# The copy of a batch's sums out of PSUM moves from ScalarE's order into VectorE's, and the query parts become 832 columns wide

## The chip, the cores and the metric

The kernel runs on one core of a Trainium2 chip. The metric is the device time of one execution in microseconds (us), first instruction to last, with what the launch adds around it. The engines are named as in the profile: PE is TensorE's matmul and PEld its weight load, DVE is VectorE, ACT is ScalarE, POOL is GpSimd, SP is SyncE, and SPq is SP's queue of DMA issues.

## What is computed

One layer of graph attention over 3327 nodes with 128 "dimensions" of 8 heads each, added to its input. `d` below runs over the 128 dimensions, and for each of them a full 3327 x 3327 softmax is taken:

```python
h = jnp.maximum(_layernorm(x, axis=-1), 0.0)            # x: 3327 x 128
q = (h @ Wq.T).reshape(d, n, 8); k, v likewise          # d = 128, n = 3327
a = jnp.einsum('dnh,dmh->dnm', q, k) * scale
a = a + adj + adj                                       # adj: 3327 x 3327
a = jax.nn.softmax(a, axis=2)
out = jnp.einsum('dnm,dmh->dnh', a, v)
x = x + out.reshape(n, 8 * d) @ Wo.T
```

Two numbers set the scale: 128 softmaxes over 3327 x 3327 scores are 1.4 billion exponentials, and each score also wants one addition (its bias from `adj`) and two passes through PE.

## The kernel before

`prepare` (norm, projections) and `project` (the last product) are short; `attend` is the kernel, and only it is touched.

**Parts and batches.** The 3327 queries are cut into 4 parts (`PARTS`). All parts have one width, `W` = 834 columns; they start 831 columns apart (`STEP`), so neighbours overlap by 3 columns, which are computed twice. For a part, the transposed bias (`bias`, 26 tiles of 128 keys x 834 queries) is first built on the chip: `adj` is loaded in 7 blocks of rows (`RT`; the last has 66), VectorE takes each row's maximum (L731) and subtracts it (L734), PE transposes (L657), ScalarE copies to `bias` (L760 to L762). Then the part runs 128 batches, one for each `d`, two in a loop step (`pair`, `b` = 0 or 1).

**A batch.** It goes over 26 tiles of 128 keys, `t` = 0 to 25. PE writes a tile's 128 x 834 scores into PSUM (`score`, L679); there are three places for them (`SLOTS`; tile 25 skips one, so that it shares its place with tile 23, and so does tile 5 with tile 2, tile 8 with tile 5). A tile then goes one of two ways:

- 20 tiles are *direct* ("d"): VectorE adds the bias and writes to SBUF (`xd`, L749), and ScalarE takes the exponential of three of them at once, in place (L800, 2502 columns). These groups are called G0 (tiles 0, 1, 2), G1 (4, 5, 6), G2 (8, 9, 10), G3 (12, 13, 14), G4 (16, 17, 18), G5 (20, 21, 22) and G6 (24 and 25, two tiles).
- 6 tiles are *factored* ("g": 3, 7, 11, 15, 19, 23): ScalarE takes the exponential straight out of PSUM (L806), and GpSimd multiplies by the bias's exponential (L829). They are called g3 to g23.

ScalarE's order in a batch is g3, G0, g7, G1, g11, G2, g15, G3, g19, G4, g23, G5, G6. PE then multiplies each tile's weights with the values and sums over the batch (`weigh`, L700) into one of two places in PSUM (`acc`, by `b`); it scores 9 tiles ahead of what it weighs (`AHEAD`).

**The sums' copy.** When a batch's 26 tiles are summed, somebody must copy 105 x 209 numbers from `acc` to `attended` in SBUF, and SP stores them to memory (`store`, L613). In the kernel before this is `take` on ScalarE (L789). It stands not behind its own batch but in the next one, in front of the unit with number 7, which is G3: `if n == 7 and previous is not None: take(*previous)`. The last batch's copy of a part follows the part's loop.

**Order.** Every engine runs its own instructions in the order written, and waits on counters: `scored`, `biased`, `exped`, `factored`, `weighed` (one step for a tile or unit), `acc_free` (one for a copy), `out_stored`. VectorE's instruction for a tile waits for `scored` and for the `weighed` that frees its buffer; PE's `score` waits until the tile that had the place in PSUM before has been read (`biased` or `exped`).

Of the kernel before, what the change touches and what calls it, by code (L numbers as in the profile page):

```python
# [6 lines left out]
N = 3327  # L7
D = 128
H = 8
P = 128  # L10
NT = (N + P - 1) // P
# [1 line left out]
LAST = N - (NT - 1) * P  # L13
FLAT = NPAD * P
PARTS = 4
STEP = N // PARTS
W = N - (PARTS - 1) * STEP
RT = (W + P - 1) // P
RLAST = W - (RT - 1) * P
CH = 4  # L20
QR = P // CH
CHS = [W * c // CH for c in range(CH + 1)]
CHW = max(CHS[c + 1] - CHS[c] for c in range(CH))
# [391 lines left out]
class Path:  # L415


    def __init__(self, name, factored):
        self.name = name
        self.factored = factored  # L420
        self.kind = ["g" if factored and t % 4 == 3 else "d" for t in range(NT)]

        self.skip = NT - 1
        assert (NT + 1) % SLOTS == 0
        self.nd, self.ng = self.kind.count("d"), self.kind.count("g")

        self.order = sorted(range(NT), key=lambda t: t + (2 if self.kind[t] == "g" else 0))

        self.group, self.ring = (3, RING) if factored else (2, 2)
        direct = [t for t in range(NT) if self.kind[t] == "d"]  # L430
        self.full = self.nd // self.group

        self.ahead = 9 if factored else 4
        assert 2 * self.full % self.ring == 0
        self.groups = [tuple(direct[n:n + self.group]) for n in range(0, self.nd, self.group)]

        self.exps = sorted(self.groups + [(t,) for t in range(NT) if self.kind[t] == "g"],
                           key=lambda unit: unit[-1] - (1.5 if self.kind[unit[0]] == "g" else 0))
        self.ne = len(self.exps)
# [89 lines left out]
def attention_programs(nc, sem, path, adj, qk_d, shift_d, v_d, o_d, bias, nat, keys, queries, values, xd, xg,  # L529
# [27 lines left out]
    def load_adjacency(sp, part, tiles):  # L557
        for j in tiles:
            if j in (2, 3):

                sp.wait_ge(weighed, part * (D * NT) + CREDIT)
            elif j >= 4:

                sp.wait_ge(turned, part * (RT * NG) + (j - 3) * NG + START)
            else:
                sp.wait_ge(turned, part * (RT * NG) + START)
            sp.dma_start(nat[j % 4][0:rows_of[j], :],
                         adj[bass.ds(part * STEP + j * P, rows_of[j]), :]).then_inc(nat_loaded[j % 4], 16)

    def load_batch(sp, d, part, b, loaded, shifted=True):  # L570

        for s in range(SPLIT):
            r = SPLIT + s * SPLIT * H
            sp.dma_start(keys[b][r:r + SPLIT * H, :], qk_d[:, 1, :, bass.ds(d * N, NPAD)]).then_inc(loaded, 16)
            sp.dma_start(queries[b][r:r + SPLIT * H, :],
                         qk_d[s, 0, :, bass.ds(d * N + part * STEP, W)].unsqueeze(0).to_broadcast([SPLIT, H, W])
                         ).then_inc(loaded, 16)
        if shifted:
            sp.dma_start(queries[b][0:SPLIT, :], shift_d[:, bass.ds(d * N + part * STEP, W)]).then_inc(loaded, 16)

    BATCH_DMAS = 2 * SPLIT + 1

    def sync(sp):

        for s, credit in ((scored, CREDIT), (weighed, CREDIT)):
            sp.sem_inc(s, credit)
        for s in (*acc_free, *out_stored, turned, biased, factored):
            sp.sem_inc(s, START)
        sp.sem_inc(copied, NG)
        if not path.factored:  # L590
            for s in (m_scored, m_added, m_run, m_stored):
                sp.sem_inc(s, START)

        def attend_part(part, last=False):

            def load(pair, b):
                d = pair * 2 + b
                done = (part * D + d) * NT

                sp.wait_ge(scored, done - NT + CREDIT)  # L600

                sp.wait_ge(weighed, done - NT + CREDIT)
                load_batch(sp, d, part, b, qk_loaded[b])

                first = P * VROW - d * (VROW - NT * VC)
                sp.dma_start(values[b][:, :], value_band(v_d, first)).then_inc(v_loaded[b], 16)

            def store(pair, b):
                d = pair * 2 + b
                sp.wait_ge(acc_free[b], part * HALF + pair + 2)  # L610
                for c in range(CH):
                    w = CHS[c + 1] - CHS[c]
                    sp.dma_start(o_d[:, bass.ds(d * N + part * STEP + CHS[c], w)],  # L613
                                 attended[b][32 * c:32 * c + VC, 0:w]).then_inc(out_stored[b], 16)

            load_adjacency(sp, part, range(2, 4))
            if not path.factored:
                load_adjacency(sp, part, range(4, RT))
                find_maxima_sync(sp, part)
            for b in range(2):  # L620
                load(0, b)
            if path.factored:
                load_adjacency(sp, part, range(4, RT))
            with sp.Fori(1, HALF) as pair:
                for b in range(2):
                    load(pair, b)
                    store(pair - 1, b)
            if not last:
                load_adjacency(sp, part + 1, range(2))
            for b in range(2):  # L630
                store(HALF - 1, b)

        load_adjacency(sp, 0, range(2))
        with sp.Fori(0, PARTS - 1) as part:
            attend_part(part)
        attend_part(PARTS - 1, last=True)
        for b in range(2):
            sp.wait_ge(out_stored[b], 16 * CH * HALF * PARTS + START)

    def tensor(pe):  # L640
        with pe.Fori(0, PARTS) as part:
# [2 lines left out]
            for b in range(2):  # L644
                pe.wait_ge(acc_free[b], part * HALF + 1)
            for j in range(RT):
                rows = rows_of[j]
                tile = part * RT + j
                if path.factored:
                    pe.wait_ge(nat_exp, tile + 1)  # L650
                pe.wait_ge(nat_ready, tile + 1)
                for k, (t0, n) in enumerate(GROUPS):

                    pe.wait_ge(copied, tile * NG + k + 1)
                    for t in range(t0, t0 + n):
                        cols = min(P, N - t * P)
                        last = nc.tensor.transpose(group_bank(k)[0:cols, P * (t - t0):P * (t - t0) + rows],  # L657
                                                   nat[j % 4][0:rows, t * P:t * P + cols], ident[0:rows, 0:rows])
                    last.then_inc(turned, 1)
            if not path.factored:  # L660
                find_maxima_tensor(pe, part)
# [60 lines left out]
    def vector(dve):  # L722
        amax = small[:, 0:4]
        with dve.Fori(0, PARTS) as part:
# [10 lines left out]
                                        ALU.subtract, ALU.mult).then_inc(nat_ready, 1)  # L735
            if not path.factored:
                find_maxima_vector(dve, part)
            with dve.Fori(0, HALF) as pair:

                dve.wait_ge(copied, (part + 1) * (NG * RT) + NG)  # L740
                for b in range(2):
                    before = part * D + pair * 2 + b
                    for t in range(NT):
                        if path.kind[t] != "d":
                            continue
                        dve.wait_ge(scored, before * NT + t + 1 + CREDIT)

                        dve.wait_ge(weighed, before * NT + path.weighed_since(b, t) + CREDIT)
                        nc.vector.tensor_tensor(xd[:, path.buffer(b, t), :], scores[:, path.slot(t), 0:W], bias[:, t, :],  # L749
                                                ALU.add).then_inc(biased, 1)  # L750

    def group_bank(k):
        return banks[:, k, :] if k < 6 else acc[:, k - 6, :]
# [10 lines left out]
    def scalar(act):  # L764
# [5 lines left out]
        with act.Fori(0, PARTS) as part:  # L770
# [11 lines left out]
                    copy_groups(part, j - 1)  # L782
            copy_groups(part, RT - 1)

            def take(pair, b):

                act.wait_ge(weighed, (part * D + pair * 2 + b + 1) * NT + CREDIT)
                act.wait_ge(out_stored[b], (part * HALF + pair) * (16 * CH) + START)
                nc.scalar.copy(attended[b][0:96 + VC, :], acc[0:96 + VC, b, 0:CHW]).then_inc(acc_free[b], 1)  # L789

            def batch(pair, b, previous):
                before = part * D + pair * 2 + b
                for n, unit in enumerate(path.exps):
                    if n == 7 and previous is not None:
                        take(*previous)
                    first, last = path.buffer(b, unit[0]), path.buffer(b, unit[-1])
                    if path.kind[unit[0]] == "d":
                        act.wait_ge(biased, before * nd + path.before(unit[-1], "d") + 1 + START)
# [6 lines left out]
                        act.wait_ge(weighed, before * NT + path.weighed_since(b, t) + CREDIT)  # L805
                        nc.scalar.activation(xg[:, first, :], scores[:, path.slot(t), 0:W], ACT.Exp).then_inc(exped, 1)  # L806

            batch(0, 0, None)
            batch(0, 1, (0, 0))
            with act.Fori(1, HALF) as pair:  # L810
                batch(pair, 0, (pair - 1, 1))
                batch(pair, 1, (pair, 0))
            take(HALF - 1, 1)

    def gpsimd(pool):
        if not path.factored:
# [24 lines left out]
    def find_maxima_sync(sp, part):  # L841
        with sp.Fori(0, D) as d:
# [4 lines left out]
            sp.wait_ge(m_scored, seen * NT + START)  # L847
            load_batch(sp, d, part, 0, m_loaded, shifted=False)
            sp.wait_ge(m_ready, seen + 1)
            at = d * N + part * STEP  # L850
            sp.dma_start(shift_d[:, bass.ds(at, (RT - 1) * P)].rearrange("s (r n) -> r s n", n=P),
                         cpiece[0:RT - 1]).then_inc(m_stored, 16)
            sp.dma_start(shift_d[:, bass.ds(at + (RT - 1) * P, RLAST)].unsqueeze(0),
# [243 lines left out]
```

## Time and profile before

| | us |
|---|---|
| median of 3 runs (10764.63 to 10767.64) | 10767.48 |
| the profiled execution's own time | 10767.71 |
| its span, first to last instruction | 10765.9 |
| PE busy | 10242.4 (95%) |
| VectorE busy | 10236.5 (95%) |
| ScalarE busy | 10255.0 (95%) |
| GpSimd busy | 5904.6 (55%) |
| DMA, mean rate | 49 GB/s |

The profiled execution is an ordinary one: its time is that of the timed runs. The three big engines are each busy for 95% of the span, so the busy shares alone don't tell which one the others wait for. Two cautions go with them. A matmul's busy time is modelled, and neighbouring instructions overlap: the record of an instruction on VectorE or ScalarE begins before that of the one ahead of it has ended. What an instruction takes from its engine is therefore the distance from its start to the next one's start, not its length; in this text that distance is called the instruction's *pitch*.

### The profile page before, as it was taken

To read this page: it belongs to the slowest core of one execution; us is meant where nothing else is said; L and a number is where in the kernel's file an instruction comes from. 1 tells how busy PE (TensorE), PEld (TensorE's weight loads), DVE (VectorE), ACT (ScalarE), POOL (GpSimd) and SP (SyncE) were. 2 spreads that over 40 slices of the span, in tenths; PEclk is the share of its full clock that TensorE was granted. 3 is DMA by queue.
4 is the path that set the end of the run, shared out by engine and by line. 5 is a ranking of instruction groups with operands and counts; after the bars stand their busy time and mean duration, and the time that the engine had idled before them with its cause. 6 is when DMAs were issued, how large, how long until landed. Compare 5 with 4: busy or idle time off the path is not lost. (4 is left out here: it accounts for less than half of the span.)

```text
span 10765.9 us, 531572 instructions
## 1 busy us (share of the span) xinstructions
PE 10242.4 (95%) x215026; PEld 5684.4 (53%) x215026; DVE 10236.5 (95%) x10586; ACT 10255.0 (95%) x7639; POOL 5904.6 (55%) x3135
## 2 busy tenths in 40 slices
PE   6699999999899999999989999999998999999998
PEld 3355555555555555555545555555554555555555
DVE  8799999999899999999989999999998999999997
ACT  5699999999899999999989999999998999999996
POOL 4355555555455555555545555555554555555553
PEclk9799999999999999999999999999999999999999
DMA  8211111111211111111121111111111111111113
GB/s 266 99 39 39 38 37 39 39 38 38 75 34 39 37 39 39 39 37 39 39 70 38 38 39 39 38 38 39 39 52 57 38 39 39 37 38 39 39 37 92
DMA packets 326837, 532.07 MB, mean 49 GB/s; under 512 B 40015, under 2 KB 282198, under 8 KB 319958
## 3 DMA queue, kind: packets, MB, share of 16 engines
q1 hardware_dynamic: 326750, 530.76, 14.9%
q8 instruction: 72, 1.18, 0.0%
q14 instruction: 15, 0.12, 0.0%
HBM read 437.70 MB, written 92.91 MB: 49 GB/s over the span
## 5 line engine op out<-in xcount | busy, mean ns | idle before, releaser
L749 DVE TENSOR_TENSOR arena<-scores,arena 128x834 f32<-128x834 f32 x10240 | 9771.1, 1019 | 304.8 <-PE scores L679 245.2
L829 POOL TENSOR_TENSOR arena<-arena 128x834 f32<-128x834 f32 x3072 | 5786.8, 1884 | 4587.8 <-ACT arena L806 4587.8
L800 ACT ACTIVATE arena<-arena 128x2502 f32<-128x2502 f32 (+1 forms) x3584 | 7829.9, 2204 | 85.7 <-DVE arena L749 85.3
L679 PE MATMUL scores<-queries,keys 75*32 75x512 bf16 (+1 forms) x106496 | 7137.9, 341 | 134.8 <-ACT arena L806 107.5
L700 PE MATMUL acc<-arena,values 128*9 128x209 f32 (+1 forms) x106496 | 7116.8, 339 | 53.1 <-ACT arena L800 2.3
L679 PEld LDWEIGHTS scores<-queries,keys 75*32 75x32 bf16 x106496 | 2726.1, 96 | 2497.7 <-DVE arena L749 777.0
L700 PEld LDWEIGHTS acc<-arena,values 128*9 128x9 f32 x106496 | 2688.5, 90 | 2158.1 <-ACT arena L800 608.5
L806 ACT ACTIVATE arena<-scores 128x834 f32<-128x834 f32 x3072 | 2657.0, 865 | 23.5 <-PE scores L679 23.0
L657 PE MATMUL scores<-ident,nat 128*128 128x128 f32 x384 | 64.0, 341 | 179.2 <-ACT arena L760 91.3
L234 POOL TENSOR_TENSOR arena<-nat,arena 128x1024 bf16<-128x1024 f32 x52 | 110.8, 2131 | 144.2 <-ACT arena L316 144.1
L789 ACT COPY attended_sb<-acc 105x209 f32<-105x209 f32 x512 | 174.4, 341 | 5.8 <-PE acc L700 5.8
L657 PEld LDWEIGHTS scores<-ident,nat 128*128 128x128 f32 x384 | 57.3, 178 | 184.9 <-ACT arena L760 93.4
L731 DVE TENSOR_REDUCE small<-nat 128x1 f32<-128x3327 f32 x16 | 57.8, 3613 | 87.9 <-DMA nat<-in_adj 87.9
L270 PE MATMUL scores<-arena 128*128 128x512 f32 x208 | 103.7, 623 | 34.9 <-DVE nat L375 34.3
L776 ACT ACTIVATE nat<-nat 128x768 f32<-128x768 f32 x16 | 13.5, 844 | 123.2 <-DVE nat L734 123.2
L316 ACT CAST arena<-nat 128x1024 bf16<-128x1024 f32 x52 | 54.5, 1048 | 55.1 <-DVE nat L375 54.9
L380 DVE TENSOR_REDUCE arena<-nat 128x128 f32<-128x1024 f32 x52 | 100.2, 1927 | 0.0
L1045 ACT COPY arena<-scores 128x1024 f32<-128x1024 f32 x26 | 26.3, 1013 | 70.4 <-PE scores L1012 70.4
L270 PEld LDWEIGHTS scores<-arena 128*128 128x128 f32 x208 | 36.3, 194 | 86.7 <-issue 86.6
L760 ACT COPY arena<-scores 128x512 f32<-128x512 f32 (+1 forms) x168 | 79.4, 579 | 0.0
L276 PE MATMUL scores<-arena 128*128 128x128 f32 x416 | 53.2, 281 | 23.3 <-DVE arena L384 23.3
L375 DVE SCALAR_TENSOR_TENSOR nat<-scores,arena 128x1024 f32<-128x1024 f32 x52 | 63.4, 1219 | 9.6 <-ACT nat L313 9.6
(79 smaller groups left out, 758.8 us busy)
## 6 DMA issues: line engine op xcount, KB each, us to landing
keys<-qk_pieces SPq DMA_DIRECT2D x1536, 156.0 KB
queries<-qk_pieces SPq DMA_DIRECT2D x1536, 39.1 KB
values<-values SPq DMA_DIRECT2D x512, 117.0 KB, 4.9
qk_pieces<-arena SPq DMA_DIRECT2D x13, 3072.0 KB, 15.0
values<-arena SPq DMA_DIRECT2D x26, 1152.0 KB, 7.1
nat<-in_adj SPq DMA_DIRECT2D x16, 1663.5 KB, 17.3
attended<-attended_sb SPq DMA_DIRECT2D x1024, 7.3 KB
attended<-attended_sb SPq DMA_DIRECT2D x1024, 7.3 KB
```

Of the source, the lines that this page charges most:

```text
L234: nc.gpsimd.tensor_tensor(pieces[b][:, 2, m, :, a, :], by_feature(rest[2 * a + m]), pieces[b][:, 1, m, :, a, :], ALU.subtract).then_inc(th ...
L270: last = nc.tensor.matmul(banks[:, 2 * m + s, :], h_t[a], w_t[m][:, 4 * s:4 * s + 4, :].rearrange("p h g -> p (h g)"), start=True, stop=True)
L380: nc.vector.reduce_sum(norm[b][:, m, a, :], square[m].rearrange("p (h g) -> p g h", g=P), axis=AX.X).then_inc(normed[m], 1)
L657: last = nc.tensor.transpose(group_bank(k)[0:cols, P * (t - t0):P * (t - t0) + rows], nat[j % 4][0:rows, t * P:t * P + cols], ident[0:rows ...
L679: last = nc.tensor.matmul(scores[QR * c:QR * (c + 1), path.slot(t), a:a + w], keys[b][:, t * P + QR * c:t * P + QR * (c + 1)], queries[b][ ...
L700: last = nc.tensor.matmul(acc[32 * c:32 * c + VC, b, 0:w], values[b][:, t * VC:(t + 1) * VC], e[:, CHS[c]:CHS[c + 1]], start=(k == 0), sto ...
L749: nc.vector.tensor_tensor(xd[:, path.buffer(b, t), :], scores[:, path.slot(t), 0:W], bias[:, t, :], ALU.add).then_inc(biased, 1)
L760: return copy(bias[:, t0:t0 + n, j * P:j * P + rows], bank[:, 0:n, 0:rows])
L789: nc.scalar.copy(attended[b][0:96 + VC, :], acc[0:96 + VC, b, 0:CHW]).then_inc(acc_free[b], 1)
L800: nc.scalar.activation(e, e, ACT.Exp).then_inc(exped, 1)
L806: nc.scalar.activation(xg[:, first, :], scores[:, path.slot(t), 0:W], ACT.Exp).then_inc(exped, 1)
L829: nc.gpsimd.tensor_tensor(e[:, :], e[:, :], bias[:, t, :], ALU.mult).then_inc(factored, 1)
```

## The change

`take` moves from the function of ScalarE to that of VectorE, as a `tensor_copy`. On VectorE it stands in the next batch in front of the direct tile with number `take_at` = 9, which is tile 12. (There is also a general path, not taken with this data, that has a 7.) VectorE's first pair of batches is written out ahead of its loop, and ScalarE's no longer is. The parts become 832 columns wide: three of them start 832 columns apart, and the last starts at 2495, one column before the end of the third. A batch's sums are now 4 x 208 columns. The last block of a part's `adj` has 64 rows, and is transposed as if it had 96. SP's loop over the parts is written out four times, since the starts are now constants of the program.

```diff
-STEP = N // PARTS
-W = N - (PARTS - 1) * STEP
+W = (N + PARTS - 1) // PARTS
+STARTS = [min(part * W, N - W) for part in range(PARTS)]
...
+        self.take_at = 9 if factored else 7
...
-        with sp.Fori(0, PARTS - 1) as part:
+        for part in range(PARTS):
             attend_part(part)
-        attend_part(PARTS - 1, last=True)
...
-                rows = rows_of[j]
+                turned_rows = max(rows_of[j], 96)
...
-            with dve.Fori(0, HALF) as pair:
-
-                dve.wait_ge(copied, (part + 1) * (NG * RT) + NG)
-                for b in range(2):
-                    before = part * D + pair * 2 + b
-                    for t in range(NT):
-                        if path.kind[t] != "d":
-                            continue
-                        dve.wait_ge(scored, before * NT + t + 1 + CREDIT)
...
+            def take(pair, b):
+
+                dve.wait_ge(weighed, (part * D + pair * 2 + b + 1) * NT + CREDIT)
+                dve.wait_ge(out_stored[b], (part * HALF + pair) * (16 * CH) + START)
+                nc.vector.tensor_copy(attended[b][0:96 + VC, :], acc[0:96 + VC, b, 0:CHW]).then_inc(acc_free[b], 1)
+
+            def batch(pair, b, previous):
+                before = part * D + pair * 2 + b
+                direct = [t for t in range(NT) if path.kind[t] == "d"]
+                for n, t in enumerate(direct):
+                    if n == path.take_at and previous is not None:
+                        take(*previous)
+                    dve.wait_ge(scored, before * NT + t + 1 + CREDIT)
...
+            dve.wait_ge(copied, (part + 1) * (NG * RT) + NG)
+            batch(0, 0, None)
+            batch(0, 1, (0, 0))
+            with dve.Fori(1, HALF) as pair:
+                batch(pair, 0, (pair - 1, 1))
+                batch(pair, 1, (pair, 0))
+            take(HALF - 1, 1)
...
-            def take(pair, b):
-
-                act.wait_ge(weighed, (part * D + pair * 2 + b + 1) * NT + CREDIT)
-                act.wait_ge(out_stored[b], (part * HALF + pair) * (16 * CH) + START)
-                nc.scalar.copy(attended[b][0:96 + VC, :], acc[0:96 + VC, b, 0:CHW]).then_inc(acc_free[b], 1)
-
-            def batch(pair, b, previous):
+            def batch(pair, b):
                 before = part * D + pair * 2 + b
-                for n, unit in enumerate(path.exps):
-                    if n == 7 and previous is not None:
-                        take(*previous)
+                for unit in path.exps:
...
-            batch(0, 0, None)
-            batch(0, 1, (0, 0))
-            with act.Fori(1, HALF) as pair:
-                batch(pair, 0, (pair - 1, 1))
-                batch(pair, 1, (pair, 0))
-            take(HALF - 1, 1)
+            with act.Fori(0, HALF) as pair:
+                for b in range(2):
+                    batch(pair, b)
```

ScalarE's queue in the middle of a batch before, from g15 over the copy to G3 (`arena<-scores` is a factored tile, `arena<-arena` a group; register and wait instructions stand between, and what a wait waits for stands in brackets):

```order
L803 REGISTER_ALU
L805 REGISTER_ALU [waits fast_scored]
L806 ACTIVATE arena<-scores 128x834 [waits fast_weighed]
L787 REGISTER_ALU
L788 ISA [waits fast_weighed]
L789 COPY attended_sb<-acc 105x209 [waits fast_out_stored0]
L798 REGISTER_ALU
L800 ACTIVATE arena<-arena 128x2502 [waits fast_biased]
```

The same place of ScalarE's queue now:

```order
L809 REGISTER_ALU
L811 REGISTER_ALU [waits fast_scored]
L812 ACTIVATE arena<-scores 128x832 [waits fast_weighed]
L804 REGISTER_ALU
L806 ACTIVATE arena<-arena 128x2496 [waits fast_biased]
```

G3 now follows g15 directly; the copy with its two waits and its register instruction is gone.

VectorE's queue in the middle of a batch before, tile 10 and tile 12:

```order
L746 REGISTER_ALU
L748 REGISTER_ALU [waits fast_scored]
L749 TENSOR_TENSOR arena<-scores,arena 128x834 [waits fast_weighed]
L746 REGISTER_ALU
L749 TENSOR_TENSOR arena<-scores,arena 128x834 [waits fast_weighed,fast_scored]
```

The same place of VectorE's queue now:

```order
L752 REGISTER_ALU
L754 REGISTER_ALU [waits fast_scored]
L755 TENSOR_TENSOR arena<-scores,arena 128x832 [waits fast_weighed]
L742 REGISTER_ALU
L743 ISA [waits fast_weighed]
L744 COPY attended_sb<-acc 105x208 [waits fast_out_stored0]
L752 REGISTER_ALU
L755 TENSOR_TENSOR arena<-scores,arena 128x832 [waits fast_weighed,fast_scored]
```

Between tile 10 and tile 12 there are now the copy, its two waits and one more register instruction.

## Rows read from the trace of the kernel before

**Rows 1.** The page's part 1: busy time, share of the span, instructions by engine.

```profile
PE 10242.4 (95%) x215026; PEld 5684.4 (53%) x215026; DVE 10236.5 (95%) x10586; ACT 10255.0 (95%) x7639; POOL 5904.6 (55%) x3135
```

**Rows 2.** Busy time by windows: two neighbouring batches, each from copy to copy.

```profile
core 0: us, PE busy (x) PEld busy (x) DVE busy (x) ACT busy (x) POOL busy (x), PEclk, DMA share, GB/s
4004.02:4023.62 19.60, 19.24 (x420) 10.59 (x416) 19.08 (x21) 19.43 (x16) 11.29 (x6) 1.00 0.12 39
4023.62:4043.23 19.61, 19.26 (x420) 10.52 (x416) 19.08 (x21) 19.44 (x16) 11.32 (x6) 1.00 0.12 38
```

**Rows 3.** ScalarE's timeline, one batch: start, length, engine, line, tile, count, [idle before, releaser].

```profile
4009.34 0.88 ACT L806 ACTIVATE arena<-scores 128x834 f32<-128x834 f32 x1
...
4014.82 2.29 ACT L800 ACTIVATE arena<-arena 128x2502 f32<-128x2502 f32 x1 [0.17 <-DVE arena L749]
...
4022.87 0.86 ACT L806 ACTIVATE arena<-scores 128x834 f32<-128x834 f32 x1
4023.61 0.34 ACT L789 COPY attended_sb<-acc 105x209 f32<-105x209 f32 x1
4023.82 2.32 ACT L800 ACTIVATE arena<-arena 128x2502 f32<-128x2502 f32 x1
...
4028.94 0.89 ACT L806 ACTIVATE arena<-scores 128x834 f32<-128x834 f32 x1
```

**Rows 4.** PE's timeline, the same batch: scores of tile 25, then of 5 and 8.

```profile
4010.28 0.54 PE L679 MATMUL scores<-queries,keys 75*32 75x512 bf16 x8 [0.21 <-ACT arena L806]
...
4014.84 0.54 PE L679 MATMUL scores<-queries,keys 75*32 75x512 bf16 x8
...
4016.97 0.53 PE L679 MATMUL scores<-queries,keys 75*32 75x512 bf16 x8
4017.33 0.53 PE L700 MATMUL acc<-arena,values 128*9 128x208 f32 x8
```

**Rows 5.** VectorE's timeline, the same batch: tile 24, then tiles 25, 0, 1, 2.

```profile
4009.75 1.03 DVE L749 TENSOR_TENSOR arena<-scores,arena 128x834 f32<-128x834 f32 x1 [0.23 <-PE scores L679]
4010.96 3.83 DVE L749 TENSOR_TENSOR arena<-scores,arena 128x834 f32<-128x834 f32 x4 [0.18 <-PE scores L679]
```

**Rows 6.** VectorE's timeline in short windows: tiles 6 and 8; 9 and 10; 14 and 16.

```profile
4016.57 2.10 DVE L749 TENSOR_TENSOR arena<-scores,arena 128x834 f32<-128x834 f32 x2
...
4018.59 1.95 DVE L749 TENSOR_TENSOR arena<-scores,arena 128x834 f32<-128x834 f32 x2
...
4022.32 2.10 DVE L749 TENSOR_TENSOR arena<-scores,arena 128x834 f32<-128x834 f32 x2
```

**Rows 7.** Groups by line: count | busy us, mean ns of one | idle before, releasers.

```profile
L749 DVE TENSOR_TENSOR arena<-scores,arena 128x834 f32<-128x834 f32 x10240 | 9771.1, 1019 | 304.8 <-PE scores L679 245.2
L789 ACT COPY attended_sb<-acc 105x209 f32<-105x209 f32 x512 | 174.4, 341 | 5.8 <-PE acc L700 5.8
L384 DVE COPY arena<-scores 128x1024 f32<-128x1024 f32 x26 | 31.7, 1219 | 0.0
```

**Rows 8.** VectorE's timeline in `prepare`: a copy out of PSUM, and a short instruction.

```profile
134.05 1.21 DVE L384 COPY arena<-scores 128x1024 f32<-128x1024 f32 x1
135.19 0.67 DVE L388 TENSOR_TENSOR arena<-arena 128x256 f32<-128x256 f32 x1
...
136.21 0.23 DVE L360 TENSOR_SCALAR arena<-arena 128x128 f32 x1 [0.35 <-DVE arena L388]
136.35 1.22 DVE L375 SCALAR_TENSOR_TENSOR nat<-scores,arena 128x1024 f32<-128x1024 f32 x1
```

**Rows 9.** VectorE's timeline between the first and the second part.

```profile
2899.78 1.03 DVE L749 TENSOR_TENSOR arena<-scores,arena 128x834 f32<-128x834 f32 x1 [0.18 <-PE scores L679]
2900.72 3.61 DVE L731 TENSOR_REDUCE small<-nat 128x1 f32<-128x3327 f32 x1
...
2914.85 3.62 DVE L731 TENSOR_REDUCE small<-arena 128x1 f32<-128x3327 f32 x1 [3.02 <-DMA arena<-in_adj]
...
2946.44 3.62 DVE L731 TENSOR_REDUCE small<-nat 128x1 f32<-128x3327 f32 x1 [20.47 <-DMA nat<-in_adj]
```

**Rows 10.** ScalarE's timeline there: the last copy of the first part.

```profile
2904.16 0.34 ACT L789 COPY attended_sb<-acc 105x209 f32<-105x209 f32 x1 [1.46 <-PE acc L700]
```

**Rows 11.** SP's queue there: the loads of the next part's blocks 4 and 5.

```profile
2923.36 0.94 SPq L567 DMA_DIRECT2D nat<-in_adj  x2
```

**Rows 12.** PE's timeline there: transposes of blocks 0, 5 and 6.

```profile
2908.59 5.38 PE L657 MATMUL scores<-ident,nat 128*128 128x128 f32 x24 [4.58 <-issue]
...
2958.97 3.09 PE L657 MATMUL scores<-ident,nat 128*128 128x128 f32 x24
...
2964.47 3.12 PE L657 MATMUL scores<-ident,arena 66*128 66x66 f32 x24 [2.19 <-ACT arena L760]
```

More of the change, by code:

```diff
@@ L567, in load_adjacency @@
             sp.dma_start(nat[j % 4][0:rows_of[j], :],
-                         adj[bass.ds(part * STEP + j * P, rows_of[j]), :]).then_inc(nat_loaded[j % 4], 16)
+                         adj[STARTS[part] + j * P:STARTS[part] + j * P + rows_of[j], :]).then_inc(nat_loaded[j % 4], 16)
     def load_batch(sp, d, part, b, loaded, shifted=True):
@@ L575, in load_batch @@
             sp.dma_start(queries[b][r:r + SPLIT * H, :],
-                         qk_d[s, 0, :, bass.ds(d * N + part * STEP, W)].unsqueeze(0).to_broadcast([SPLIT, H, W])
+                         qk_d[s, 0, :, bass.ds(d * N + STARTS[part], W)].unsqueeze(0).to_broadcast([SPLIT, H, W])
                          ).then_inc(loaded, 16)
         if shifted:
-            sp.dma_start(queries[b][0:SPLIT, :], shift_d[:, bass.ds(d * N + part * STEP, W)]).then_inc(loaded, 16)
+            sp.dma_start(queries[b][0:SPLIT, :], shift_d[:, bass.ds(d * N + STARTS[part], W)]).then_inc(loaded, 16)
     BATCH_DMAS = 2 * SPLIT + 1
@@ L592, in sync, with attend_part @@
                 sp.sem_inc(s, START)
-        def attend_part(part, last=False):
+        def attend_part(part):
             def load(pair, b):
@@ L612, in store @@
                     w = CHS[c + 1] - CHS[c]
-                    sp.dma_start(o_d[:, bass.ds(d * N + part * STEP + CHS[c], w)],
+                    sp.dma_start(o_d[:, bass.ds(d * N + STARTS[part] + CHS[c], w)],
                                  attended[b][32 * c:32 * c + VC, 0:w]).then_inc(out_stored[b], 16)
@@ L627, in attend_part @@
                     store(pair - 1, b)
-            if not last:
+            if part + 1 < PARTS:
                 load_adjacency(sp, part + 1, range(2))
@@ L656, in tensor @@
                         cols = min(P, N - t * P)
-                        last = nc.tensor.transpose(group_bank(k)[0:cols, P * (t - t0):P * (t - t0) + rows],
-                                                   nat[j % 4][0:rows, t * P:t * P + cols], ident[0:rows, 0:rows])
+                        last = nc.tensor.transpose(group_bank(k)[0:cols, P * (t - t0):P * (t - t0) + turned_rows],
+                                                   nat[j % 4][0:turned_rows, t * P:t * P + cols],
+                                                   ident[0:turned_rows, 0:turned_rows])
                     last.then_inc(turned, 1)
@@ L737, in vector @@
                 find_maxima_vector(dve, part)
-            with dve.Fori(0, HALF) as pair:
-                dve.wait_ge(copied, (part + 1) * (NG * RT) + NG)
-                for b in range(2):
-                    before = part * D + pair * 2 + b
-                    for t in range(NT):
-                        if path.kind[t] != "d":
-                            continue
-                        dve.wait_ge(scored, before * NT + t + 1 + CREDIT)
-                        dve.wait_ge(weighed, before * NT + path.weighed_since(b, t) + CREDIT)
-                        nc.vector.tensor_tensor(xd[:, path.buffer(b, t), :], scores[:, path.slot(t), 0:W], bias[:, t, :],
-                                                ALU.add).then_inc(biased, 1)
+            def take(pair, b):
[9 more added lines that the diff above has]
+                    dve.wait_ge(scored, before * NT + t + 1 + CREDIT)
+                    dve.wait_ge(weighed, before * NT + path.weighed_since(b, t) + CREDIT)
+                    nc.vector.tensor_tensor(xd[:, path.buffer(b, t), :], scores[:, path.slot(t), 0:W], bias[:, t, :],
+                                            ALU.add).then_inc(biased, 1)
+            dve.wait_ge(copied, (part + 1) * (NG * RT) + NG)
[5 more added lines that the diff above has]
+            take(HALF - 1, 1)
     def group_bank(k):
@@ L849, in find_maxima_sync @@
             sp.wait_ge(m_ready, seen + 1)
-            at = d * N + part * STEP
+            at = d * N + STARTS[part]
             sp.dma_start(shift_d[:, bass.ds(at, (RT - 1) * P)].rearrange("s (r n) -> r s n", n=P),
```

## The prediction

> **What bounds the kernel now.** I read the page's busy shares first [rows 1]: PE, VectorE and ScalarE are each busy for 95%, so none is the bound by its share, and the question has to go to one batch, since 512 of them make up nearly the whole span. The windows of two neighbouring batches [rows 2] give its period, 19.60 us (19.61 the next), with ScalarE busy for 19.43, PE for 19.24 and VectorE for 19.08 of it. Nobody is idle for more than half a microsecond, and yet nobody is always busy: a loop of waits through several engines sets the period. The timelines show it, in one batch.
>
> ScalarE starts g23 at 4009.34 [rows 3] and has read it after 0.88, at 4010.22. PE waits for just that: its scores of tile 25 go where tile 23 was, and they start at 4010.28, after 0.21 of idling that the view puts down to L806 [rows 4]. VectorE waits for these scores: tile 25 starts at 4010.96, and tiles 25, 0, 1, 2 follow without a gap and end at 4014.79 [rows 5]. ScalarE waits for tile 2: G0 starts at 4014.82, after 0.17 of idling put down to L749. From there ScalarE works without a pause, g15 at 4022.87, the copy at 4023.61, G3 at 4023.82, to the next g23 at 4028.94 [rows 3]. That closes the loop, 28.94 - 9.34 = 19.60, the whole period. Call it **path A**. The copy lies in it, with a pitch of 23.82 - 23.61 = 0.21.
>
> A second path has the same beginning and end, but stays on VectorE longer: **path B** goes from tile 2 on through tile 14, and then to G3, which needs tile 14. Tile 14 starts at 4022.32 [rows 6] and takes 1.02 [rows 7], so it ends at 4023.34; ScalarE starts 0.03 behind a tile that it waits for (4014.79 to 4014.82 above), so G3 could start at 4023.37. It starts at 4023.82. Path B has 0.45 to spare: it is 19.15 long. Between tiles 2 and 14 VectorE itself waits once: tiles 6 and 8 are 2.10 - 1.03 = 1.07 apart, tiles 9 and 10 only 1.95 - 1.02 = 0.93 [rows 6]. The 0.14 are PE's: the scores of tile 5 start 0.05 after tile 2 has ended, those of tile 8 come 2.13 later, and VectorE takes tile 8 up 0.67 after that [rows 4]. Nothing in the change touches this, and path B keeps it.
>
> **The copy leaves ScalarE.** Path A loses 0.21. Who is late next is path B.
>
> **The copy comes to VectorE.** It has no row there, so I bound it. VectorE's copy of 1024 columns out of PSUM takes 1.219 and its addition of 834 takes 1.019 [rows 7]: 200 ns for 190 columns, 1.05 ns a column. For 208 columns that makes 1.219 - 816 x 1.05 ns = 0.36. But the next instruction starts before a copy has ended, 1.14 after the start of one that takes 1.21 [rows 8], 0.07 to 0.08 earlier. So the pitch is 0.28. The ends: 0.21, as on ScalarE, and 0.36, its whole length. I take 0.28, since its rows are the same engine, the same kind of instruction and the same memory. The copy stands in front of tile 12, so it lies on path B.
>
> The Trainium skill speaks against the move here: "VectorE: DVE Perf Modes", section on the TRN2 errata, gives a PSUM source 120 cycles plus the columns at 0.96 GHz on VectorE, and 172 plus the columns at 1.2 GHz on ScalarE. An estimate by that page is 0.34 for this copy on VectorE and 0.32 on ScalarE, where the trace has 0.341 for ScalarE's [rows 7]. With 0.34 as the pitch, path B would be 19.45 and the time 10,691.
>
> **The copy's waits.** It waits for the sums of its batch. PE's last weights before tile 9's scores are those at 4017.33 [rows 4], 0.53 long, and VectorE reaches the copy after tile 10, which starts at 4019.52 (4018.59 + 0.93) [rows 6], so after 4020.4: 2.5 us later. It also waits for the store of the copy two batches back, a whole batch ago. So neither wait costs anything, and PE, which wants the place in PSUM again only a batch later, gets it sooner than before.
>
> **VectorE's whole round.** 20 tiles of 0.93 and the copy make 18.9, and with tile 8's 0.14 19.0, still under 19.35. Tile 16 has a wait like tile 8's (tiles 14 and 16 are 2.10 - 1.03 apart [rows 6]), which the copy ahead of it covers.
>
> **The narrower parts.** 2 of 834 columns are 0.24% of all that streams; of 19.6 us that is at most 0.05, and I take 0.04 on both paths, since some of each is hand-over between engines. The last block's transposes take 96 columns where they took 66: 24 of them took 3.12 with 66 columns and 3.09 with 128 [rows 12], so that costs nothing.
>
> **The sum.** Path A becomes 19.60 - 0.21 - 0.04 = 19.35. Path B becomes 19.15 + 0.28 - 0.04 = 19.39, and is now the longer. A batch gains 0.21, not 0.25. The first batch of a part has no copy in it, so 508 of 512 count: 508 x 0.21 = 107. The profiled execution's own time is 10767.7, 0.2 above the median of the runs, so the two are one number here: 10,661, rounded to **10,660 us**.
>
> **Between the parts.** VectorE now has the last copy of a part, which must wait for the last sums: at 2904.16 on ScalarE [rows 10]. Queued behind it are the row maxima of the next part, the first of which began at 2900.72 [rows 9]. It would begin at 2904.16 + 0.28, 3.7 later, three times in the run. What hides that: block 2's maximum begins at 2914.85, and only after 3.02 of waiting for its load, and block 4's at 2946.44 after 20.47 of waiting for a load [rows 9] that SP issues at 2923.36 [rows 11]. Block 4 takes the place of block 0 in SBUF, so SP must wait for block 0's transposes; these run from 2908.59 for 5.4 [rows 12], and 3.7 later they end at 2917.7, still ahead of SP. I cost it at nothing. Were the cover gone, it would be 3 x 3.7 = 11. SP's loop written out saves a branch and no more.
>
> **The rivals.**
> *Path A stays the longer one.* If the copy's pitch on VectorE is 0.24 or less, the period is 19.35, the gain 508 x 0.25 = 127, the time 10,641. For it speaks ScalarE's 0.21, against it that VectorE's own copy loses no more than 0.08 by overlap [rows 8]. Chance 0.17.
> *The copy runs by itself.* Its whole length counts, 0.36: path B is 19.47, the time 10,702; if the tile ahead of it also gives up its overlap of 0.09, 19.56 and 10,747. Against it: the copy and the addition in [rows 8] overlap. Chance 0.14. The Trainium skill has this as a rule, in "VectorE: DVE Perf Modes", section "The DRAIN you can't avoid": "the next op does not start until the 8-stage pipe empties". By that rule the chance would be far higher, but the rows above show the next instruction starting before the end of the one ahead.
> *The copy breaks VectorE's stream, and the kernel gets slower.* Before it and behind it stand register and wait instructions, which today are handled behind 0.93 of streaming; behind 0.28 they may not be. It decides from a pitch of 0.49 on (0.28 + 0.21), where path B is back at 19.60. The worst that I can bound is a whole tile's pitch, 0.93: path B 20.04, 508 x 0.44 more, 10,991. Against it: VectorE has started an instruction 0.14 after a short one [rows 8], and at a part's end the maximum follows the last tile by 0.94, with loop ends and branches in between [rows 9]. Chance 0.06.
> *The period doesn't move.* A third path, not seen because it is as long as A, would hold 19.60: 10,766. Against it: PE's steps of 0.71 (2.13 for three) make 18.5 for 26, and VectorE's round 19.0. Chance 0.05.
>
> **How the numbers follow.** The forecast has the remaining 0.58. The range goes from 10,632 (path A with the full 0.05 for the columns, and a little for the boundaries) to 10,712 (the copy by itself, and the boundaries' 11); it leaves out slower, no change and the worse half of the copy running alone. A measurement of this kernel can tell 0.2% from no change, about 21 us: 10,746 to 10,789. Faster has the forecast and the first two rivals, 0.88 with a little off for 10,747; the same has 0.06, slower 0.06.
>
> **What would show it.** Right: batches of 19.39 in the windows; on ScalarE no gap between g15 and G3 but a wait of some 0.04 to 0.05 for VectorE at G3; the copy on VectorE with a length of 0.36 and tile 12 starting 0.28 after it; tiles 24 and 25 still waiting, but less in all than the 0.41 now [rows 5]; tiles 14 and 16 0.93 to 0.94 apart. Wrong: a wait in front of the copy, tile 12 starting more than 0.36 behind it, ScalarE's waits in front of G1 or G2, or a boundary that is longer than before. If ScalarE waits only at G0, path A is the longer and the time is under 10,650.

## The result and the profile after

The changed kernel takes 10620.15 us (median of 4 runs, 10620.12 to 10620.64) against 10767.17 of the kernel before: 0.9865 of it, with a 95% interval of 0.9852 to 0.9878. That is 147 us faster. The forecast was 107 us, 10,660, with a range from 10,632 to 10,712; the time lies 12 us under the range.

The page's busy shares, which answer to [rows 1], say little again:

```profile
PE 10153.8 (96%) x215026; PEld 5337.7 (50%) x215026; DVE 10292.6 (97%) x11098; ACT 10130.7 (95%) x7127; POOL 6211.8 (59%) x3135
```

The windows of two neighbouring batches, from one G0 to the next (columns as in [rows 2]), say more:

```profile
4000.23:4019.50 19.27, 19.04 (x416) 9.88 (x416) 19.15 (x22) 19.19 (x14) 11.82 (x6) 1.00 0.12 39
4019.50:4038.86 19.36, 19.12 (x416) 9.89 (x416) 19.23 (x22) 19.19 (x14) 11.99 (x7) 1.00 0.12 39
```

Both were to be 19.39. One batch of a pair is nearly that, and the other is 0.09 shorter. So two things are to be explained: why 19.36, and why 19.27.

ScalarE's timeline of these batches, with the steps of [rows 3] (L806 is a group, L812 a factored tile; G0, then g15, G3 and g23, then G0 again, and so on):

```profile
4000.23 2.29 ACT L806 ACTIVATE arena<-arena 128x2496 f32<-128x2496 f32 x1 [0.17 <-DVE arena L755]
...
4008.26 0.85 ACT L812 ACTIVATE arena<-scores 128x832 f32<-128x832 f32 x1
4009.04 2.29 ACT L806 ACTIVATE arena<-arena 128x2496 f32<-128x2496 f32 x1
...
4014.15 0.85 ACT L812 ACTIVATE arena<-scores 128x832 f32<-128x832 f32 x1
...
4019.50 2.29 ACT L806 ACTIVATE arena<-arena 128x2496 f32<-128x2496 f32 x1
...
4033.42 0.85 ACT L812 ACTIVATE arena<-scores 128x832 f32<-128x832 f32 x1
...
4038.86 2.29 ACT L806 ACTIVATE arena<-arena 128x2496 f32<-128x2496 f32 x1 [0.17 <-DVE arena L755]
```

From g15 to G3 it is 0.78, where g15 alone takes 0.74 (22.87 to 23.61 in [rows 3]): ScalarE now stands still for 0.04 in front of G3. VectorE's timeline shows what for (the second line is a window that shows tiles 14 and 16 alone):

```profile
4005.85 0.36 DVE L744 COPY attended_sb<-acc 105x208 f32<-105x208 f32 x1
4006.13 19.07 DVE L755 TENSOR_TENSOR arena<-scores,arena 128x832 f32<-128x832 f32 x20
...
4007.99 1.95 DVE L755 TENSOR_TENSOR arena<-scores,arena 128x832 f32<-128x832 f32 x2
```

The copy is 0.36 long, and tile 12 starts 0.28 after it. Tile 14 starts at 4007.99, ends at 4009.01, and G3 starts 0.03 later. Path B is the loop: from G0 at 4000.23 to G3 at 4009.04 it is 8.81. ScalarE's own work from G0 to G3 was 9.00 with the copy in it, and would be 8.77 without the copy and with the narrower tiles.

The 0.09 stand between g23 and tile 25. PE's scores of tile 25: the first line is from a batch that ends early, the second from one that ends late:

```profile
4015.06 0.54 PE L680 MATMUL scores<-queries,keys 75*32 75x512 bf16 x8 [0.16 <-ACT arena L812]
...
4034.33 0.54 PE L680 MATMUL scores<-queries,keys 75*32 75x512 bf16 x8 [0.15 <-ACT arena L812]
```

and VectorE's tile 25 in the same two batches (windows that show one instruction each):

```profile
4015.65 1.02 DVE L755 TENSOR_TENSOR arena<-scores,arena 128x832 f32<-128x832 f32 x1
...
4035.01 1.02 DVE L755 TENSOR_TENSOR arena<-scores,arena 128x832 f32<-128x832 f32 x1
```

PE starts 0.06 after g23 has ended in both (4014.15 + 0.85 and 4033.42 + 0.85). VectorE takes the tile up 0.59 after PE's start in one and 0.68 after it in the other, as it did in all batches before (10.96 - 10.28 in [rows 4, 5]). The order of VectorE's instructions has the reason. These are the last two tiles, 24 and 25, of the second batch of a pair, before:

```
L748 REGISTER_ALU [waits fast_scored]
L749 TENSOR_TENSOR arena<-scores,arena 128x834 [waits fast_weighed]
L746 REGISTER_ALU
L748 REGISTER_ALU [waits fast_scored]
L749 TENSOR_TENSOR arena<-scores,arena 128x834 [waits fast_weighed]
```

and after:

```
L754 REGISTER_ALU [waits fast_scored]
L755 TENSOR_TENSOR arena<-scores,arena 128x832 [waits fast_weighed]
L752 REGISTER_ALU
L755 TENSOR_TENSOR arena<-scores,arena 128x832 [waits fast_weighed,fast_scored]
```

A tile has two waits, and the one written first stands on the next instruction in the stream, which mostly is the register instruction that computes the second wait's number. Tile 25 of a pair's second batch waits until its buffer's last user, tile 25 of the first batch, has been weighed: the 26th weight of that batch. The copy in that batch waits for the very same number, so the number is there already, the register instruction falls away, and the wait for the scores moves onto the tile's own instruction. In a pair's first batch the same number is written by way of `pair - 1`, and nothing is shared. Just ahead of the late tile 25 the trace has the register instruction, 40 ns long; it starts at 4034.9, when PE's scores are done (4034.33 + 0.54), and tile 25 starts behind it. Around the early one's start, from 4015.4 to 4015.7, there is none.

```profile
L754 DVEq ALU_OP  x1: 40/40/40, 4034.9 to 4034.9; - x1
```

The boundary between the first and the second part, which answers to [rows 9, 10]: the copy waits for the last sums, the maxima queue behind it, and block 4's waits for its load, 19.28 where it was 20.47.

```profile
2866.30 0.38 DVE L744 COPY attended_sb<-acc 105x208 f32<-105x208 f32 x1 [3.46 <-PE acc L701]
2866.83 3.62 DVE L732 TENSOR_REDUCE small<-nat 128x1 f32<-128x3327 f32 x1 [0.16 <-issue]
...
2908.27 3.62 DVE L732 TENSOR_REDUCE small<-nat 128x1 f32<-128x3327 f32 x1 [19.28 <-DMA nat<-in_adj]
```

### The profile page after: what moved, and what is told of

Same layout as the page of the kernel before. It is cut to its first block and busy times, and to the rows that moved or that the text cites. A ratio compares the mean times of both kernels' runs of the same rounds, so it can differ in the third digit from the quotient of the medians.

```text
span 10618.3 us, 531157 instructions
## 1 busy us (share of the span) xinstructions
PE 10153.8 (96%) x215026; PEld 5337.7 (50%) x215026; DVE 10292.6 (97%) x11098; ACT 10130.7 (95%) x7127; POOL 6211.8 (59%) x3135
## 5 line engine op out<-in xcount | busy, mean ns | idle before, releaser
L755 DVE TENSOR_TENSOR arena<-scores,arena 128x832 f32<-128x832 f32 x10240 | 9725.5, 1017 | 103.4 <-PE scores L680 38.8
L832 POOL TENSOR_TENSOR arena<-arena 128x832 f32<-128x832 f32 x3072 | 6094.0, 1984 | 4132.6 <-ACT arena L812 4132.6
L806 ACT ACTIVATE arena<-arena 128x2496 f32<-128x2496 f32 (+1 forms) x3584 | 7770.2, 2183 | 63.0 <-DVE arena L755 42.8
L680 PE MATMUL scores<-queries,keys 75*32 75x512 bf16 (+1 forms) x106496 | 7042.6, 340 | 124.4 <-ACT arena L812 79.8
L701 PE MATMUL acc<-arena,values 128*9 128x208 f32 x106496 | 7007.4, 339 | 3.4 <-ACT arena L806 2.3
L680 PEld LDWEIGHTS scores<-queries,keys 75*32 75x32 bf16 x106496 | 2436.2, 95 | 2844.6 <-DVE arena L755 1250.9
L701 PEld LDWEIGHTS acc<-arena,values 128*9 128x9 f32 x106496 | 2632.3, 90 | 2009.0 <-ACT arena L806 266.6
L812 ACT ACTIVATE arena<-scores 128x832 f32<-128x832 f32 x3072 | 2615.7, 851 | 22.6 <-PE scores L680 21.9
L744 DVE COPY attended_sb<-acc 105x208 f32<-105x208 f32 x512 | 187.0, 365 | 13.8 <-PE acc L701 13.8
```

The lines of the kernel that those rows point to most:

```text
L680: last = nc.tensor.matmul(scores[QR * c:QR * (c + 1), path.slot(t), a:a + w], keys[b][:, t * P + QR * c:t * P + QR * (c + 1)], queries[b][ ...
L701: last = nc.tensor.matmul(acc[32 * c:32 * c + VC, b, 0:w], values[b][:, t * VC:(t + 1) * VC], e[:, CHS[c]:CHS[c + 1]], start=(k == 0), sto ...
L744: nc.vector.tensor_copy(attended[b][0:96 + VC, :], acc[0:96 + VC, b, 0:CHW]).then_inc(acc_free[b], 1)
L806: nc.scalar.activation(e, e, ACT.Exp).then_inc(exped, 1)
L832: nc.gpsimd.tensor_tensor(e[:, :], e[:, :], bias[:, t, :], ALU.mult).then_inc(factored, 1)
```

## The experiments

The theory to be tested: path B is the loop, with the copy on it at a pitch of 0.28, and the surplus over the forecast is the 0.09 of the moved wait and a g23 that is read in 0.85 in place of 0.88. The rivals: the surplus came with the narrower parts, or with the copy's leaving ScalarE. All runs below were timed beside the kernel before: at 10766.0 for the two halves of the change, the copy's own number and the copy in front of tile 16, and at 10765.6 for the others. The changed kernel's 10620.15 is from beside 10767.17, so a distance to it can be off by 1 or 2 us. "First" and "second" are a pair's batches.

**The two halves of the change apart.** The copy alone, with the old parts:

```diff
-W = (N + PARTS - 1) // PARTS
-STARTS = [min(part * W, N - W) for part in range(PARTS)]
+W = N - (PARTS - 1) * (N // PARTS)
+STARTS = [part * (N // PARTS) for part in range(PARTS)]
```

> The copy on VectorE as in the change, but parts of 834 columns that start 831 apart, as before. Theory (the copy's place makes path B the loop, and in the second batch of each pair tile 25's wait for its scores stands on the tile's own instruction, 0.09 shorter): batches of 19.43 and 19.34, mean 19.38 if g23's record keeps the 0.88 it has in the kernel before, and 10,658; 19.35 and 10,640 if g23 ends at 0.85 without the narrower parts too. Rival (what the prediction missed came with the columns): both batches of a pair 19.43, 10,681, and no difference between the two.

Measured: 10640.0 (0.9884, 0.9867 to 0.9900). Its windows, G0 to G0:

```profile
3987.86:4007.26 19.40, 19.17 (x416) 10.10 (x416) 19.27 (x22) 19.24 (x14) 11.38 (x7) 1.00 0.12 39
4007.26:4026.57 19.31, 19.10 (x416) 10.24 (x416) 19.19 (x22) 19.23 (x14) 11.19 (x6) 1.00 0.11 39
```

The pair's difference of 0.09 is there with the old columns, and so is the short g23. The columns alone are the kernel before with the new `W` and `STARTS` and all that hangs on them, and `take` where it was:

> The parts of 832 columns (with the longer transposes and SP's loop written out) but the copy on ScalarE as before. Theory: path A loses 0.04, 19.56 a batch, 10,745, and both batches of a pair alike. Rival (what the prediction missed came with the columns): the columns are worth 0.04 + 0.07 a batch, 10,709 or less, with g23's record at 0.85 and GpSimd's tiles at 1.98 in place of 1.88.

Measured: 10741.1 (0.9977, 0.9968 to 0.9987), all batches alike:

```profile
4004.22:4023.78 19.56, 19.20 (x416) 10.10 (x416) 19.04 (x21) 19.39 (x14) 11.94 (x7) 1.00 0.12 39
```

So the columns alone are worth 25, 0.04 a batch as forecast, and the copy's move alone 126 (10766.0 - 10640.0); on top of the move the columns bring 20 (10640.0 - 10620.15). The rival that puts the surplus on the columns falls.

**The wait at tile 25.** The copy's wait gets another number, one weight more, so that it is no longer the number that tile 25 waits for:

```diff
-            def take(pair, b):
+            def take(pair, b, more=1):
...
-                dve.wait_ge(weighed, (part * D + pair * 2 + b + 1) * NT + CREDIT)
+                dve.wait_ge(weighed, (part * D + pair * 2 + b + 1) * NT + CREDIT + more)
...
-            take(HALF - 1, 1)
+            take(HALF - 1, 1, 0)
```

> The changed kernel, in which the copy waits for one tile's weights more than it needs (these are long done when VectorE reaches the copy), so that its number is no longer the one tile 25 waits for. In the second batch of a pair the register instruction in front of tile 25 is back, and with it the wait for the scores stands there. Theory: the second batch goes from 19.27 to 19.36, all alike, and 254 x 0.09 = 22 are lost: 10,643. Rival (the 0.09 comes from elsewhere, the columns or the place of the sums): 10,620, still 19.36 and 19.27.

Measured: 10641.5 (0.9885, 0.9868 to 0.9901), 21 us more than the changed kernel, and

```profile
4008.16:4027.51 19.35, 19.12 (x416) 9.93 (x416) 19.21 (x22) 19.18 (x13) 11.88 (x7) 1.00 0.12 39
4027.51:4046.87 19.36, 19.12 (x416) 9.88 (x416) 19.22 (x22) 19.20 (x13) 11.91 (x7) 1.00 0.12 39
```

The short batch is gone. The register instructions that compute the number of a tile's second wait (L754), and carry its first, are 256 more, one for each pair's second batch (254 were said beforehand). The first row is the changed kernel's, the second this run's:

```profile
L754 DVEq ALU_OP  x6400: 40/40/40, 388.2 to 10492.4; - x194
```

```profile
L754 DVEq ALU_OP  x6656: 40/40/40, 388.3 to 10514.8; - x196
```

The other way round, VectorE's two waits of a tile change places, so that the one for the scores is on the tile's instruction for every tile:

```diff
-                    dve.wait_ge(scored, before * NT + t + 1 + CREDIT)
-
                     dve.wait_ge(weighed, before * NT + path.weighed_since(b, t) + CREDIT)
+
+                    dve.wait_ge(scored, before * NT + t + 1 + CREDIT)
```

> The changed kernel with VectorE's two waits of a tile written in the other order: the one for the weights, long fulfilled, stands on the register instruction ahead of the tile, and the one for the scores on the tile's own instruction, for every tile. Theory (a wait on a register instruction costs the tile behind it 0.09 when it is the one that ends last): tile 25 gains 0.09 in the batches that had not got it yet and tile 8 gains 0.09 in all, so path B drops below path A, and path A is 19.235 in all batches: 10,578. Rival (the wait on the tile's instruction costs as much, and the 0.09 in every second batch came from the shared number sparing an instruction): 10,620.

Measured: 10577.8 (0.9827, 0.9810 to 0.9843), and all batches alike and shorter:

```profile
4003.12:4022.36 19.24, 18.98 (x416) 9.89 (x416) 19.16 (x22) 19.16 (x14) 11.91 (x7) 1.00 0.12 39
4022.36:4041.59 19.23, 18.98 (x416) 9.91 (x416) 19.15 (x22) 19.15 (x13) 11.88 (x7) 1.00 0.12 39
```

The same exchange in the kernel before, with its copy on ScalarE and its 834 columns:

> The kernel before with the two waits of a tile swapped on VectorE, nothing else: the copy on ScalarE, parts of 834 columns. Theory: path A loses the 0.09 at tile 25 in all batches, 19.51 a batch, 512 x 0.09 = 45 less, 10,721. Rival (the 0.09 is to be had only where the copy's number is shared): 10,766.

Measured: 10719.9 (0.9959, 0.9944 to 0.9973), 46 us less than before, from two lines that change places:

```profile
4015.23:4034.74 19.51, 19.13 (x416) 10.70 (x416) 19.15 (x21) 19.43 (x14) 11.29 (x7) 1.00 0.13 39
```

The 0.09 go with the instruction that carries the wait. They depend on neither the copy's place nor the columns nor which batch it is. Nor do they come from one instruction fewer: with the exchanged waits in the changed kernel all 10240 tiles have the register instruction, and all batches are short.

```profile
L754 DVEq ALU_OP  x10240: 40/40/40, 387.4 to 10448.5; - x197
```

Tile 8, where VectorE also waits for PE, gains the 0.09 too. The rows are tiles 6 and 8, in the changed kernel and with the waits exchanged there (windows that show these two alone):

```profile
4001.97 2.10 DVE L755 TENSOR_TENSOR arena<-scores,arena 128x832 f32<-128x832 f32 x2
```

```profile
4004.86 2.01 DVE L755 TENSOR_TENSOR arena<-scores,arena 128x832 f32<-128x832 f32 x2
```

**The copy on path B.** It goes behind tile 14, in front of tile 16:

```diff
-        self.take_at = 9 if factored else 7
+        self.take_at = 12 if factored else 7
```

> The changed kernel with the copy in front of tile 16 in place of tile 12, so behind tile 14 and off path B. Theory: G3 no longer waits for tile 14, G0 to G3 goes from 8.81 to 8.77, path A is the loop again: 19.32 and 19.23, mean 19.27, 10,599. Rival (path A was the longer one all along, and the wait at G3 has slack behind it): 10,620. Rival (VectorE's whole round is the bound): 10,620 or worse, since the wait at tile 16 covers half of the copy only.

Measured: 10600.6 (0.9846, 0.9830 to 0.9863), 20 us less than the changed kernel. Two batches, and then ScalarE's g15 and G3, 0.74 apart, so without the 0.04:

```profile
3993.46:4012.70 19.24, 19.04 (x416) 9.79 (x416) 19.12 (x22) 19.16 (x14) 11.83 (x7) 1.00 0.11 39
4012.70:4032.02 19.32, 19.13 (x416) 9.79 (x416) 19.18 (x22) 19.16 (x13) 11.98 (x7) 1.00 0.12 39
```

```profile
4020.73 0.86 ACT L812 ACTIVATE arena<-scores 128x832 f32<-128x832 f32 x1
4021.47 2.29 ACT L806 ACTIVATE arena<-arena 128x2496 f32<-128x2496 f32 x1
```

Both batches are as long as the theory has path A, so in the changed kernel path B was the longer one, by these 20 us.

And a second copy of the same numbers, to a place that nobody reads, in front of the copy:

```diff
+                nc.vector.tensor_copy(small[0:96 + VC, 256:256 + CHW], acc[0:96 + VC, b, 0:CHW])
                 nc.vector.tensor_copy(attended[b][0:96 + VC, :], acc[0:96 + VC, b, 0:CHW]).then_inc(acc_free[b], 1)
```

> The changed kernel with a second copy of the same 105 x 208 numbers, to a place in SBUF that nobody reads, right in front of the copy. Theory (the copy lies on path B with a pitch of 0.28): 19.64 and 19.55 a batch, 508 x 0.28 = 142 more, 10,762, and G3 waits for tile 14 by 0.28 longer. Rival (the copy runs at its whole length of 0.365): 508 x 0.365 = 185, 10,805. Rival (the copy is off the loop, and what moved the time was its leaving ScalarE alone): under 10,640.

Measured: 10761.2 (0.9996, 0.9987 to 1.0006), 141 us more than the changed kernel. VectorE's timeline and the windows:

```profile
4016.96 0.36 DVE L744 COPY small<-acc 105x208 f32<-105x208 f32 x1
4017.24 0.36 DVE L745 COPY attended_sb<-acc 105x208 f32<-105x208 f32 x1
4017.52 2.88 DVE L756 TENSOR_TENSOR arena<-scores,arena 128x832 f32<-128x832 f32 x3
```

```profile
4011.33:4030.88 19.55, 19.29 (x416) 9.73 (x416) 19.43 (x23) 19.27 (x13) 11.80 (x6) 1.00 0.12 39
4030.88:4050.52 19.64, 19.36 (x416) 9.83 (x416) 19.50 (x23) 19.26 (x13) 11.97 (x7) 1.00 0.12 38
```

Each copy takes 0.28 from VectorE, not its 0.36, and all of the second one's 0.28 goes into the period (19.55 - 19.27, 19.64 - 19.36). With two copies on VectorE the kernel is back where it was with one on ScalarE.

**Both at once**, the copy in front of tile 16 and the waits exchanged:

> The copy in front of tile 16 and the two waits swapped, both together. Theory: path A is the loop already with the swapped waits alone, so moving the copy brings nothing more: 19.235 in all batches, 10,578. Rival (gains of the two add up, 42 and 20): 10,558.

Measured: 10575.7 (0.9824, 0.9808 to 0.9840), 2 us under the exchange alone, which its runs (10572.8 to 10577.6, against 10575.4 to 10578.7) can't tell from nothing:

```profile
4003.11:4022.34 19.23, 18.98 (x416) 9.80 (x416) 19.15 (x22) 19.15 (x14) 11.89 (x7) 1.00 0.11 39
4022.34:4041.57 19.23, 18.99 (x416) 9.85 (x416) 19.16 (x22) 19.15 (x13) 11.90 (x7) 1.00 0.12 39
```

The exchange takes 0.09 off tile 25 and off tile 8. Path B has both on it, path A only tile 25, so path B falls below path A, and a copy that leaves path B finds nothing to give. This and the exchange alone are the fastest of the runs, 45 and 42 us under the changed kernel.

## Why the prediction was right in its two paths and wrong in a hand-over

**What held.** Path A was the loop; the copy left it with 0.21, and path B, named in advance, became the longer one. Its terms came out as worked: the copy is 0.365 long (0.36 said) and takes 0.28, G3 waits for tile 14 by 0.04, tiles 14 and 16 are 0.93 apart, the columns are worth 0.04, and the boundaries cost nothing measurable: block 4 still waits 19.28, and from ScalarE's last group of the first part to its first tile of the second it is 69.2 where it was 69.6. With these terms the forecast was 19.39; the batches without the moved wait have 19.36.

The group rows of the copy, and of GpSimd's tiles, which the last section comes back to:

```profile
L744 DVE COPY attended_sb<-acc 105x208 f32<-105x208 f32 x512 | 187.0, 365 | 13.8 <-PE acc L701 13.8
L832 POOL TENSOR_TENSOR arena<-arena 128x832 f32<-128x832 f32 x3072 | 6094.0, 1984 | 4132.6 <-ACT arena L812 4132.6
```

The estimate of 0.34 by the page of the Trainium skill that was weighed against the move ("VectorE: DVE Perf Modes", the section on the TRN2 errata) came near the length, but what counts on the path is the distance to the next start, and that is 0.28, twice over in the run with two copies. The sentence that the prediction quotes from "The DRAIN you can't avoid" is limited in that same section of the Trainium skill: "A next op that is not held starts earlier". (The section behind it calls an instruction held that starts only when every earlier one of VectorE has finished.) The trace agrees with the limit: tile 12 starts 0.08 before the copy's record ends.

**What failed.** The step is the sum's "Path B becomes 19.15 + 0.28 - 0.04". Its 19.15 has in it the stretch that path B shares with path A, from g23's start over PE to tile 25: g23's record of 0.88 and 0.74 from its end to tile 25. I took that stretch over as it stood, in all batches, added the copy and subtracted the columns. Two terms in it changed:

- VectorE's hand-over, 0.68 from PE's start to tile 25, became 0.59 in the second batch of each pair. That is 256 x 0.09 = 23 us, and the run in which the copy has its own number lost 21 again. The prediction has no such mechanism, but it could have been foreseen: the order of the changed kernel's instructions shows tile 25 without its second register instruction. I read the order only around the copy, and for the copy's price, not at the places where others wait for VectorE.
- g23's record became 0.85 long where it was 0.88 [rows 3]. PE waits for its end, so that is 0.03 on either path, 508 x 0.03 = 15 us. It was not forecast, and its cause stays open. It is not the columns: with the columns alone it is 0.89, with the copy alone 0.85. The records follow what ScalarE did before. In the runs in which it stands still at G3, g23 takes 0.85 (the changed kernel, the copy alone, the copy's own number, the copy twice); in those in which it neither stands still nor copies, 0.87 to 0.88 (the copy in front of tile 16, the exchanged waits); with the copy on ScalarE, 0.88 to 0.89. ScalarE's row of g23 in the run with the columns alone, and then in the one with the copy in front of tile 16:

```profile
4018.32 0.89 ACT L806 ACTIVATE arena<-scores 128x832 f32<-128x832 f32 x1
```

```profile
4026.57 0.87 ACT L812 ACTIVATE arena<-scores 128x832 f32<-128x832 f32 x1
```

The distance from g23's start to the next one's stays 0.74 in all of them. That the record goes with the standing still is what these runs have in common; no run was made to test it. 107 + 23 + 15 are 145 of the 147 measured; the rest is within the rounding of a hundredth a batch.

**The range** was too narrow because it had the bounds of the copy and of the columns in it, but none for the hand-overs, which were taken as fixed at both ends. Of the rivals, that path A stays the longer gave the nearest time (10,641), for a reason that the trace refutes: G3 does wait for tile 14. The copy that runs by itself fell with 0.28, the broken stream with 0.28 as well, and no third path held 19.60.

## What to carry to other kernels

When engines are all busy to 95% and more, look for the closed loop of waits, add it up from start to start, and add up the loop that would be next; moving an instruction is worth the difference of the two, not its length. Count in every hand-over on the loop as a term of its own, and look in the order at which instruction carries the wait that ends last: it belongs on the engine's own instruction, and a wait that is long fulfilled belongs on the register instruction ahead of it. Here the whole change brought 147 us, 126 by the copy's move alone, and two exchanged lines on top of it brought 42 more.

## What the runs showed of the hardware

On VectorE a wait on a register instruction, when it is the one that ends last, starts the instruction behind it 0.09 later than a wait on that instruction itself; both tile 25 and tile 8 show it. The Trainium skill's "Advanced Engine Details and Errata", section "Sequencer Loop", has the outline of it: an engine's instruction is queued and waits there for its semaphore, while a control instruction is carried out by the sequencer itself. The trace agrees with that outline, and has the price: 0.59 against 0.68 from PE's start to VectorE's.

GpSimd's multiplication of a tile takes longer with 832 columns than with 834, 1.98 against 1.88 (the mean of 3072 in each run). It goes with the columns alone: the first row is of the run with the columns and the copy on ScalarE, the second of the run with the copy on VectorE and the old columns.

```profile
L829 POOL TENSOR_TENSOR arena<-arena 128x832 f32<-128x832 f32 x3072 | 6091.6, 1983 | 4255.8 <-ACT arena L806 4128.8 <-issue 126.9
```

```profile
L832 POOL TENSOR_TENSOR arena<-arena 128x834 f32<-128x834 f32 x3072 | 5780.8, 1882 | 4466.4 <-ACT arena L812 4466.4
```

GpSimd is busy for 59% of the changed kernel, and the trace has no engine that waits for these multiplications, so the longer time costs nothing here. Why it is longer was not tried.
